# Gate work at the head of a slot, and a different boundary between experts and attention, in a macaron block on eight cores

## The edit

The gate's work of a step moves from behind the dense products and the swap to ahead of them on TensorE, ahead of the exponentials on ScalarE, and its score copy to right behind the masked maximum on VectorE; `AX_ORD` follows. At the boundary, VectorE's wait for the mask moves to the first masked maximum, GpSimd's drain becomes a small memset that signals the barrier, and each of `wq`, `wk`, `wv` is loaded by one DMA of whole rows in place of two of column halves.

```diff
 for _u in range(0, END):
+    if _u in GT_SLOT:
+        AX_ORD[GT_SLOT[_u]] = len(AX_ORD)
     for _x in ROPE.get(_u, []):
         AX_ORD[_x] = len(AX_ORD)
-    if _u in GT_SLOT:
-        AX_ORD[GT_SLOT[_u]] = len(AX_ORD)
...
-                t.wait_ge(s_wv[b], 16)
+                t.wait_ge(s_wv, 16)
...
-                    t.wait_ge(s_wk[b // 4], 16)
+                    t.wait_ge(s_wk, 16)
...
-                    t.wait_ge(s_wq[b // 4], 16)
+                    t.wait_ge(s_wq, 16)
...
+            if u in GT_SLOT:
+                gate2(GT_SLOT[u])
             for key in DENSE.get(u, []):
                 dense(key)
             for key in ROPE.get(u, []):
                 swap(key)
-            if u in GT_SLOT:
-                gate2(GT_SLOT[u])
...
-        v.wait_ge(s_msk, 16)
         mine(v.memset(vv4[:, :, :, 64:65], 1.0))
...
             v.wait_ge(s_sc, j + 1)
+            if j == 0:
+                v.wait_ge(s_msk, 16)
...
             if 0 <= j + 1 < NP:
                 masked_max(j + 1)
+            if u in GT_SLOT and GT_SLOT[u][0] == "gs":
+                n = GT_SLOT[u][1]
+                v.wait_ge(s_ax, AX_ORD[GT_SLOT[u]] + 1)
+                v.tensor_copy(sc_all[:, n * NE:(n + 1) * NE], p_a[:, 0:NE]).then_inc(s_axev, 1)
...
             if 0 <= j - 1 < NP:
                 norm_o(j - 1)
-            if u in GT_SLOT and GT_SLOT[u][0] == "gs":
-                n = GT_SLOT[u][1]
-                v.wait_ge(s_ax, AX_ORD[GT_SLOT[u]] + 1)
-                v.tensor_copy(sc_all[:, n * NE:(n + 1) * NE], p_a[:, 0:NE]).then_inc(s_axev, 1)
...
+            if u in GT_SLOT:
+                lift_gt(GT_SLOT[u])
             if 0 <= j + 1 < NP:
                 exps(j + 1)
...
-            if u in GT_SLOT:
-                lift_gt(GT_SLOT[u])
             if 0 <= j < NP:
                 lift_p(j)
...
-        def load_qkv(wt, c0, h, sm_):
-            g.dma_start(wt[:].rearrange("p (k f) -> p k f", f=D)[:, :, h * 512:(h + 1) * 512],
-                        wqkv_d[:, c0 + h * 512:c0 + (h + 1) * 512].rearrange(
-                            "(k p) f -> p k f", p=128)).then_inc(sm_, 16)
-
-        for h in range(2):
-            load_qkv(wv, 2048, h, s_wv[h])
+        def load_qkv(wt, c0, sm_):
+            g.dma_start(wt[:].rearrange("p (k f) -> p k f", f=D),
+                        wqkv_d[:, c0:c0 + D].rearrange("(k p) f -> p k f", p=128)).then_inc(sm_, 16)
+
+        load_qkv(wv, 2048, s_wv)
         for s in range(XR):
             g.wait_ge(s_sct[s], stores_of(NSL[0], XR, s) * 16)
-        g.drain().then_inc(s_bar, 1)
+        g.memset(pad[:], 0.0).then_inc(s_bar, 1)
         g.wait_ge(s_bar, nb_all)
...
-        for h in range(2):
-            load_qkv(wk, 1024, h, s_wk[h])
-            load_qkv(wq, 0, h, s_wq[h])
+        load_qkv(wk, 1024, s_wk)
+        load_qkv(wq, 0, s_wq)
         g.dma_start(msk[:], biasq_d[:, :]).then_inc(s_msk, 16)
```

More of the change, by code:

```diff
@@ L182, in build_program @@
     s_w0 = ring("ld_w0_", 2)
-    s_wk, s_wq, s_wv, s_wo = ring("ld_wk", 2), ring("ld_wq", 2), ring("ld_wv", 2), sem("ld_wo")
+    s_wk, s_wq, s_wv, s_wo = sem("ld_wk"), sem("ld_wq"), sem("ld_wv"), sem("ld_wo")
     s_rp = ring("ld_rope", 2)
@@ L1255, in sync_program @@
             load_w1(i)
+    pad = keep("pad", 8, F32, 4)
     gw_raw = keep("gw_raw", KC * NE, F32, 4)
```

## The computation

```python
# x: (2, 8192, 1024) float32, 16 heads of width 64
x = x + 0.5 * ffn(layernorm(x), gate_w, expert_w)
x = x + attn(layernorm(x), Wqkv, Wout, bout)
x = x + 0.5 * ffn(layernorm(x), gate_w, expert_w)

def ffn(x, gate_w, expert_w):             # 8 experts of 1024x1024, one chosen for each token
    chosen = argmax(x @ gate_w.T, axis=-1)
    return x + expert_w[chosen] @ x

def attn(x, Wqkv, Wout, bout):
    q, k, v = split(x @ Wqkv)             # rotary embedding on q and k
    p = softmax(q @ k.T / 8 + band_bias)  # keys at most 128 positions away
    return (p @ v) @ Wout + bout
```

## The kernel as it stood

| | |
|---|---|
| time, median of 3 runs | 1033.08 us (1033.01 to 1037.78) |
| profiled execution | 1043.83 us, span of its slowest core 1042.3 us |
| TensorE matmul busy | 718.0 us (69%) |
| VectorE, ScalarE, GpSimd busy | 526.4, 480.6, 327.1 us |
| chain that ended last | PE 49%, DMA 18%, DVE 13%, issue 10%, ACT 4%, POOL 3%, POOLq 2% |

### Its profile

The page is one execution under the profiler, slowest core; times in us unless marked ns, Lnnn a source line. Parts: engine busy times, 40 slices in busy tenths (PEclk is TensorE's granted clock), DMA queues, the critical chain, the costliest instruction groups (busy, mean ns, idle before and its releaser), DMA issues.

```text
span 1042.3 us, 18283 instructions; the slowest of 8 cores (1026.8 to 1042.3 us)
## 1 busy us (share of the span) xinstructions
PE 718.0 (69%) x4968; PEld 402.5 (39%) x5048; DVE 526.4 (51%) x1377; ACT 480.6 (46%) x782; POOL 327.1 (31%) x319
## 2 busy tenths in 40 slices
PE   5820149995003978788888888888887777708996
PEld 2100124442001444454444554445555555504553
DVE  0041236782004367666566666665655454257874
ACT  0000135562004445666665666656655475306762
POOL 1043125774200143322312322122211110065884
PEclk9955569998556999999998999989988886658999
DMA  8999993743899222359873685201111087174741
GB/s 255 244 169 176 194 214 105 236 152 71 155 159 196 81 42 42 90 94 140 134 119 52 117 135 120 62 6 37 47 42 42 5 271 258 54 269 159 237 145 42
DMA packets 36797, 134.60 MB, mean 129 GB/s; under 512 B 7264, under 2 KB 15072, under 8 KB 31456
## 3 DMA queue, kind: packets, MB, share of 16 engines
q0 software_dynamic: 25904, 79.62, 39.0%
q1 hardware_dynamic: 10800, 53.82, 16.0%
HBM read 157.95 MB, written 50.33 MB: 200 GB/s over the span
## 4 chain that ended last, share of the span: by engine, by line
PE 49%; DMA 18%; DVE 13%; issue 10%; ACT 4%; POOL 3%; POOLq 2%; DVEq 1%; SPq 0%; ACTq 0%
PE big L397 11%; PE p_d L558 10%; DMA xs<-x,idx 7%; PE p_d L543 6%; PE p_d L534 4%; DVE raw L858 4%; DMA msk<-biasq 4%; DMA xtg<-xt 3%; PE p_a L598 3%; PE p_t L500 3%; PE p_s L488 2%; PE big L461 2%; DMA x<-x 2%; PE p_a L594 2%; POOLq L1129 2%
## 5 line engine op out<-in xcount | busy, mean ns | idle before, releaser
L1159 POOL TENSOR_TENSOR t<-raw,rc 128x512 bf16<-128x512 bf16 (+2 forms) x80 | 81.7, 1024 | 427.2 <-ACT raw L991 415.0
L397 PE MATMUL big<-w,xTs 128*128 x745 | 179.5, 392 | 3.2 <-ACT xTs L944 1.2
L971 ACT ACTIVATE pp<-p_s,mxn 128x384 bf16<-128x384 f32 x256 | 140.4, 582 | 89.0 <-DVE mxn L808 87.0
L808 DVE CUSTOM_DVE_ANT_0 p_s<-p_s,msk 128x384 f32<-128x384 f32 x256 | 137.8, 580 | 60.6 <-PE p_s L488 59.8
L979 ACT COPY pT<-p_t 128x768 bf16<-128x768 bf16 x128 | 102.5, 801 | 70.5 <-PE p_t L500 68.6
L397 PEld LDWEIGHTS big<-w,xTs 128*128 128x128 bf16 x768 | 75.5, 100 | 87.7 <-issue 12.0
L769 DVE SCALAR_TENSOR_TENSOR xs<-big,xs 128x512 f32<-128x512 f32 x96 | 65.1, 690 | 36.0 <-PE big L397 29.4
L413 PE MATMUL ptx<-idb,xn 128*128 128x128 bf16 x384 | 32.5, 233 | 71.4 <-ACT xn L935 71.3
L858 DVE TENSOR_TENSOR raw<-p_a,rsn 128x512 bf16<-128x512 f32 (+2 forms) x80 | 48.6, 608 | 57.7 <-PE p_a L569 56.2
L919 ACT ACTIVATE lnv<-smv,epsc 128x1 f32<-128x1 f32 x48 | 14.2, 295 | 136.5 <-DVE smv L734 133.9
L1077 POOL TENSOR_SCALAR xs<-xs,sat,sbt 128x1024 f32<-128x1024 f32 x48 | 57.4, 1196 | 55.5 <-ACT xn L935 53.6
(11 more groups left out here) (116 smaller groups left out, 1127.2 us busy)
## 6 DMA issues: line engine op xcount, KB each, us to landing
w<-wexp POOLq DMA_DIRECT2D x16, 1024.0 KB, 44.2
wexp_bf<-wexp POOLq DMA_DIRECT2D x16, 1024.0 KB, 12.0
w<-wexp_bf SPq DMA_DIRECT2D x16, 1024.0 KB, 14.7
xtg<-xt SPq DMA_DIRECT2D x5, 2048.0 KB, 17.9
lx<-x SPq DMA_DIRECT2D x18, 512.0 KB, 7.0
x<-x SPq DMA_DIRECT2D x16, 512.0 KB, 5.4
x2d<-x SPq DMA_DIRECT2D x16, 512.0 KB, 3.1
wv<-wqkv POOLq DMA_DIRECT2D x2, 1024.0 KB, 14.4
```

Source lines behind the costliest of these rows:

```text
L397: mm = t.matmul(dst, lhsT, w_k[p][k][:, bass.ds(v, 512)], start=k == 0, stop=k == KC - 1)
L808: v.tensor_tensor_reduce(sc, sc, edge, 1.0, -NEG, ALU.add, ALU.min, mxn[:, i:i + 1]).then_inc(s_mx, 1)
L971: s.activation(pp[j % 2][:, h * 384:(h + 1) * 384], p_s[:, h * 512: h * 512 + 384], AF.Exp, bias=mxn[:, i:i + 1], scale=-1.0).then_inc(s_e ...
L1159: g.tensor_tensor(t1[i % 3][:, 0:m * 128], raw[i % 4][:, 0:m * 128], rc[c % 2][:, f0:f0 + m * 128], ALU.mult).then_inc(s_t1, 1)
```

## On the chip

The edit saved 6.3% of the run time.

| | before | after |
|---|---|---|
| time, median of 4 runs each | 1034.38 us | 969.92 us (967.85 to 972.1) |
| ratio, 95% interval | | 0.9373 (0.9339 to 0.9406) |
| profiled execution; span of its slowest core | 1043.83 us; 1042.3 us (core 0) | 967.85 us; 966.3 us (core 6) |
| TensorE, VectorE, ScalarE, GpSimd busy | 718.0, 526.4, 480.6, 327.1 us | 709.7, 527.0, 477.0, 324.0 us |
| chain that ended last | PE 49%, DMA 18%, DVE 13% | PE 52%, DMA 16%, DVE 13% |

64.5 us are gone, and no engine does noticeably less work: what went is waiting. One execution of the kernel before, timed beside the fifth experiment, took 1092.88 us in a slower state of the chip, with a granted clock of 0.77 to 0.78 on four cores, and is left out of every comparison.

What follows compares the result with a forecast made beforehand. The prediction took waiting at the attention boundary, behind drain and barrier with the k and q weights as next limit, and the loop's gate waits as the cost: 1033 - 40 - 20 = 973 us, range 955 to 998.

Steps and rivals of the forecast that it cites:

- two places: Boundary between first expert stage and attention, about 40 us off the path; gate slots of the attention loop, 20 us.
- The step that said so: At the boundary: k and q weights become the next limit, DMA idle only about 6 us; first k at 310 to 317.
- The term of the loop: Gate slots of the attention loop: of TensorE's 31.3 us wait ahead of the gate's transposes, 20 us counted as gain.
- The way to a slower kernel: Weights already set attention's start, only 6 idle us return; gate copy delays exponentials in 32 slots (19 us): 1046 us; slower 0.02.

Runs made afterwards that it cites:

- the fifth experiment: The kernel before, with only VectorE's mask wait moved to the first masked maximum; 1003.71 us, ratio 0.9615 (0.9587 to 0.9643).

## Review

### Why the prediction was right

The forecast was 973 us, and 969.92 us were measured. Its two places were the right ones, and its two sizes were off in opposite directions: 40 us forecast at the boundary, 33 us found (to the first P transposes of the loop); 20 us in the loop, 34 us found. Each place and its cause were as forecast, but that the sum comes within 3 us of the time is in part luck, since the two errors pull against each other.

**The main cause at the boundary is the mask wait.** VectorE waited 65.20 us at the start of attention, until the mask had landed behind the k and q weights, though its first work there, the statistics of the rows, uses no mask. With that wait alone moved to the first masked maximum the kernel takes 0.9615 (0.9587 to 0.9643) of its time, about 39 us less on a chip where the kernel before takes 1042 us, and the first q product comes 63.0 us after the issue of the v weights in place of 99.5 us. With everything changed but the mask wait left in its old place, the kernel is 27 us slower than with the whole change. The prediction named this wait, but it let the gain hang on the barrier's opening at 255 us. The barrier matters far less: opened early, with the mask wait in its old place, it brings the first q product only 7.2 us forward (99.5 to 92.3 us), whole-row loads included.

**The drain was worth a quarter to a half of what it showed.** It held GpSimd for 19.56 us on the path of the kernel before. Put back into the changed kernel it holds it for 18.62 us and costs about 5 us: the ratio is 0.942 against 0.9373, with intervals that overlap, and the first q product comes at 69.4 in place of 64.6 us. So little, because in the changed kernel the first q product waits for the q weights in any case, and those come through DMA engines that are busy nearly all along. With half loads, where less is waited for, the early barrier is worth 9.6 us (the first q at 53.4 in place of 63.0 us; these two runs also differ in the gate's order, which acts only behind the first q). The step that said so, that the DMA had little idle time to give and that the k and q weights become the next limit, was right, but it put the limit on the wrong product: the first k product ran on time (302.06 us on the slowest core, where 310 to 317 us were forecast), and the first q product, whose weights come behind those of k on the queue, stood 11.70 us for them and began at 315.64 us.

**The whole-row loads had no term in the sum, and they cost time.** With the half loads put back the first q product comes 11.2 us earlier (53.4 against 64.6 us after the issue of the v weights), and the kernel takes 0.9291 (0.9222 to 0.9359) of the time before; by the traces the loss is clear, by the times it lies at the edge of the uncertainty. On core 0 the boundary's 17.1 MB take 6948 packets as whole rows and 10212 as halves, but the bytes come hardly faster: all q weights had landed 64.4 us after the issue of the v weights with whole rows and 66.6 us with halves (medians of 8 cores). The first q product now waits for the second half of a matrix of which it needs the first, and that half was there after 53.3 us. This is also why the boundary brought 33 us and not 40; with the half loads back it brings 44 us (the first P transposes at 75.8 in place of 120.2 us). The early barrier's gain and the whole rows' loss nearly cancel: the late mask wait alone reaches the first q product as early as the whole change.

**The term of the loop was the one mis-sized.** The prediction took 20 us of the 31.3 us that TensorE waited ahead of the gate's transposes, taking it that a third would stay. Hardly any of it did: that wait fell to 2.9 us, and the swap's wait on the same bank stayed at 19.9 us. With the gate's order alone changed, the loop from the first P transposes to the last q product took 420.0 us in place of 454.5 us (medians of 8 cores; 417.0 to 425.7 against 450.0 to 457.6), and the kernel took 0.9727 (0.9659 to 0.9794) of its time. On core 2, where the granted clock of the loop was 0.97 before and 0.96 with the new order, the loop lost 29.7 us and the gate's waits within it fell from 30.6 to 2.1 us: nearly the whole of it. Of the median's 34.5 us, 31 stand at equal clock: cores with a granted clock of 0.97 in the loop took 450.0 and 450.6 us before and 419.2 and 419.1 us with the new order. The other 3 to 4 us go along with the clock, which was 0.95 on three cores before and 0.96 to 0.98 on all with the new order; why it was higher, no run shows.

**The way to a slower kernel did not come about.** Only the idle 6 us of the DMA would have come back if the weights had already set the start of attention; they did not, the mask did, which stood behind the k and q weights on the same queue: with the mask wait alone moved, the first q product came 36.5 us earlier. The gate's copy ahead of the exponentials on ScalarE cost little: in the loop of core 2 TensorE's wait for exponentials ahead of the scores rose from 8.2 to 10.1 us with the new order.

The parts, by the first q product: the late mask wait -36.5 us (99.5 to 63.0); from there the early barrier with half loads -9.6 us (63.0 to 53.4); whole rows +11.2 us (53.4 to 64.6). With the loop's -34.5 us this makes -69.4 us, beside 1033.9 - 962.5 = 71.4 us between the median core's spans in the two profiled executions. The timed runs, which go by the slowest core of each, give 64.5 us.

### What to carry to other kernels

At a stage boundary, ask of every wait at the head of an engine's program which of its next instructions needs it; a wait for a transfer far back on a queue, taken a stage too early, can hide the other gains there. Of two waits in series on one path, a visible 19 us may be worth 5 us once the transfers behind them are the limit, so price a wait by what would end next. Work that shares a buffer with a slow neighbour belongs where other work lies between them, and a larger transfer is no gain if its first user needs only its first half.

### What the runs showed that was not expected

GpSimd's drain waited for the data of the load that GpSimd had issued, not only for its own instructions. On core 0 the v weights landed at 253.2 + 17.1 = 270.3 us in the kernel before and the first row load behind the barrier was issued at 273.25 us; with the drain put back into the changed kernel these were 251.9 + 16.2 = 268.1 and 270.94 us: 2.95 and 2.84 us behind the landing, for two half loads and for one whole load. On all eight cores of the four kernels that have the drain the distance is 2.80 to 2.98 us, while the landing itself moves from 262.5 to 273.1 us.

Row loads on SyncE's queue come through beside a long load on GpSimd's. On core 6 of the changed kernel, issued 2.1 us after the v weights, the first row was in use 8.94 us after VectorE was ready for it, and the v weights took 24.9 us to land; with the drain put back, which holds the row loads until the v weights are there, they took 15.6 us on the same core. The Trainium skill, page "DMA: Bandwidth & Descriptors", section "Queues, rings and completion order", says that each DMA engine takes turns between the queues that have work for it, packet by packet. The trace agrees in that both transfers advance together and the longer one slows; the turns themselves it does not show.
